# Mixture of experts with channels on the partitions: x weighted per expert, experts summed in PSUM, block transposes on VectorE

**Trace summary.** One profiled execution on the slowest core, in us unless ns is written; L12 is line 12 of the kernel. 1 busy time (PEld: TensorE's weight loads), 2 busy tenths in 40 slices (PEclk: granted clock), 3 DMA queues, 4 the chain that ended last, 5 costly groups with the idle time before them and its releaser, 6 DMA issues. The chain is left out here.

```text
span 868.8 us, 18625 instructions
## 1 busy us (share of the span) xinstructions
PE 700.4 (81%) x7722; PEld 443.1 (51%) x7722; DVE 716.4 (82%) x938; ACT 368.2 (42%) x585; POOL 496.6 (57%) x279
## 2 busy tenths in 40 slices
PE   7887877689967468888888888888888887787696
PEld 3554554346645235555555555555555554456363
DVE  3998987682240099999999999999999999964998
ACT  3220001246625755565555555555555554411000
POOL 5000000000010189999999999999999999940133
PEclk9999998889979869999999999999999999997799
DMA  4000000000002557779777867787888787800001
GB/s 168 5 5 4 5 4 3 2 1 2 0 2 71 123 129 205 200 208 231 196 203 204 232 198 202 205 229 197 207 203 230 196 207 198 200 2 1 0 25 31
DMA packets 35381, 102.76 MB, mean 118 GB/s; under 512 B 7072, under 2 KB 9248, under 8 KB 35296
## 3 DMA queue, kind: packets, MB, share of 16 engines
q1 hardware_dynamic: 35072, 100.71, 44.3%
q0 software_dynamic: 224, 0.85, 0.2%
HBM read 98.00 MB, written 3.54 MB: 117 GB/s over the span
## 5 line engine op out<-in xcount | busy, mean ns | idle before, releaser
L574 POOL TENSOR_TENSOR ring<-ring,big 128x1152 f32<-128x1152 f32 x74 | 193.8, 2632 | 4.0 <-DVE ring L964 3.8
L187 PE MATMUL banks<-ring,main_params 128*128 128x288 f32 x592 | 174.5, 424 | 0.6 <-POOL ring L574 0.6
L746 ACT ACTIVATE big<-big,small 128x576 f32<-128x576 f32 x192 | 142.5, 765 | 30.4 <-DVE ring L964 15.8
L964 DVE TENSOR_TENSOR_SCAN ring<-big,banks 128x576 f32<-128x576 f32 x111 | 146.0, 1337 | 1.9 <-ACT big L746 0.5
L952 DVE TENSOR_TENSOR banks<-banks,big 128x576 f32<-128x576 f32 x192 | 141.1, 742 | 2.1 <-POOL big L560 1.6
L550 POOL COPY big<-normed 128x288 f32<-128x288 f32 x8 | 3.0, 432 | 241.7 <-DVE normed L442 241.7
L1246 PE MATMUL banks<-big,selectors 96*128 96x512 bf16 x192 | 73.0, 391 | 69.0 <-DVE ring L964 40.2
L187 PEld LDWEIGHTS banks<-ring,main_params 128*128 128x128 f32 x592 | 105.6, 192 | 36.4 <-issue 4.3
L376 PE MATMUL banks<-big 32*32 32x288 f32 x3712 | 96.0, 422 | 22.1 <-issue 18.1
L574 POOL TENSOR_TENSOR normed<-normed,big 128x1152 f32<-128x1152 f32 x36 | 94.5, 2632 | 0.3 <-DVE normed L964 0.3
L818 DVE SCALAR_TENSOR_TENSOR big<-big 128x288 f32<-128x288 f32 x216 | 93.6, 512 | 0.0
(11 more groups left out here) (172 smaller groups left out, 1149.2 us busy)
## 6 DMA issues: line engine op xcount, KB each, us to landing
big<-bc_rows SPq DMA_DIRECT2D x256, 288.0 KB, 4.4
big<-bc_rows SPq DMA_DIRECT2D x128, 144.0 KB, 4.4
bc_rows<-big SPq DMA_DIRECT2D x16, 144.0 KB, 3.4
residual<-x_in SPq DMA_DIRECT2D x2, 576.0 KB, 5.9
out<-big SPq DMA_DIRECT2D x2, 512.0 KB, 3.0
main_params<-main_in SPq DMA_DIRECT2D x1, 895.0 KB, 8.8
big<-front_in POOLq DMA_DIRECT2D x1, 574.5 KB, 5.9
experts<-experts_in SPq DMA_DIRECT2D x1, 512.0 KB, 9.2
```

Of the source, the lines that this page charges most:

```text
L187: last = nc.tensor.matmul(PS[rows, 2 * p + a, 0:HALF], lhsT, rhs[:, bass.ds(at + a * HALF, HALF)], start=start, stop=stop, skip_group_chec ...
L574: nc.gpsimd.tensor_tensor(slots, slots, CT[k % 5], ALU.mult).then_inc(weighted, 1)
L746: nc.scalar.activation(out, DT[b % 3], ACT.Exp, scale=ANEG[:, s:s + 1]).then_inc(decay_set, 1)
L964: nc.vector.tensor_tensor_scan(slot, DECAY[m % 3], place, 0.0, ALU.mult, ALU.add).then_inc(scanned, 1)
```

**Timings so far.**

- time, median of 3 runs (lowest to highest): 873.36 us (869.04 to 874.23)
- the profiled execution's own time: 870.64 us
- span of the profiled execution: 868.8 us
- TensorE / VectorE / ScalarE / GpSimd busy, share of span: 81% / 82% / 42% / 57%
- TensorE granted clock, mean: 0.953
- 780 to 819 us of the span: layer norm, logits, router's weights
- 819 to 866.3 us: experts; the last VectorE instruction ends at 866.3 us
- out stores: 2, of 512 KB on average, 3.0 us from issue to landing

**Task.**

```python
def _L1_ffn_ref(x, router_w, router_b, expert_w, expert_b):
    router_probs = jax.nn.softmax(x @ router_w + router_b, axis=-1)
    top_p, top_i = jax.lax.top_k(router_probs, K)          # K = 2 of E = 8
    top_p = top_p / jnp.sum(top_p, axis=-1, keepdims=True)
    expert_out = jnp.einsum('bnd,edc->bnec', x, expert_w) + expert_b
    gathered = jnp.take_along_axis(expert_out, top_i[..., None], axis=2)
    return jnp.einsum('bnk,bnkc->bnc', top_p, gathered)
...
t = _to_tokens(x)
t = t + _L1_ffn_ref(_ln_t(t), L1_ffn_router_w, L1_ffn_router_b, L1_ffn_expert_w, L1_ffn_expert_b)
```

**Modification.** The layout with channels on the partitions is kept to the end. The router's logits are matmuls with the router's weights stationary, taken from the centred x before it is scaled, and VectorE's 32 x 32 block transposes put the tokens of each block on the partitions; the reciprocal standard deviation is turned the same way and multiplied into the logits and, later, into the weights. The probabilities are no longer normalised over 8 experts: exp of the difference to the largest is used, and the sum over the chosen two. The weights are transposed back, spread over the 32 channels of each group by a selector matmul (K = 32) into PSUM, and VectorE multiplies them with x into XW for each of 2 halves x 8 experts. Sixteen 32 x 32 strips per expert accumulate the 8 experts' products in PSUM over the experts, with the bias as four more matmuls per half. At the end VectorE adds the residual and transposes the 32 x 32 blocks, and 16 stores write the result. The six instructions for the bias's bf16 parts and GpSimd's sums are gone. The expert parameters that are loaded grow from 512 KB to 896 KB, the main ones shrink by 256 KB.

```diff
@@ -519,13 +490,15 @@
                 if n >= 0 and n % DS == DS - 1 and n // DS + PREPARED < B:
                     store_rows(n // DS + PREPARED)
 
-            out_v = out.rearrange("(g p i) c -> p g (i c)", g=GROUPS, p=TOK)
-            yt_v = YT.rearrange("p (g r) -> p g r", g=GROUPS)
-            for m in range(0, BANKS_XT, 2):
-                here = slice(XT * m * C, min(XT * (m + 2), TI) * C)
-                sp.wait_ge(yt_set, min(m + 2, BANKS_XT))
-                sp.dma_start(out_v[:, :, here], yt_v[:, :, here]).then_inc(stored, 16)
-            sp.wait_ge(stored, 16 * ((BANKS_XT + 1) // 2))
+            out_v = out.rearrange("(g j a r i) c -> a g r j (i c)", g=GROUPS, j=J, a=2, i=RUN)
+            for a in range(2):
+                for v in range(2):
+                    js = slice(2 * v, 2 * v + 2)
+                    sp.wait_ge(turned_y, 2 * a + v + 1)
+                    for g in range(GROUPS):
+                        rows = YT[a][C * g:C * (g + 1), :].rearrange("p (j x) -> p j x", j=J)
+                        sp.dma_start(out_v[a, g, :, js, :], rows[:, js, :]).then_inc(stored, 16)
+            sp.wait_ge(stored, 16 * 4 * GROUPS)
 
 
         @block.gpsimd
...
@@ -762,9 +724,17 @@
                 if m // DS + 1 < B and 4 <= m % DS < 8:
                     softplus(m // DS + 1, m % DS - 4)
 
-            ln_act(act, 4, 2)
+            bring_table(ACT.Sqrt, 4)
+            for a in range(2):
+                act.wait_ge(ln_cent, 2 * 4 + a + 1)
+                nc.scalar.activation(halves(SQ, a), quad(a), ACT.Square).then_inc(ln_sq, 1)
+            act.wait_ge(ln_var, 4 + 1)
+            nc.scalar.activation(STD4, PS[:, 0, 0:SPAN], ACT.Sqrt, bias=EPS[:, 2:3]).then_inc(ln_std, 1)
+            bring_table(ACT.Exp, 9)
             act.wait_ge(lg_sub, 1)
-            nc.scalar.activation(LG, LG, ACT.Exp).then_inc(lg_exp, 1)
+            nc.scalar.activation(PR, LG, ACT.Exp).then_inc(lg_exp, 1)
+            act.wait_ge(lg_second, 1)
+            nc.scalar.activation(DROW[:, 0:NT], MROW[:, NT:2 * NT], ACT.Exp).then_inc(lg_exp, 1)
 
 
...
@@ -987,7 +941,10 @@
                     if d == 1:
                         dve.wait_ge(x3_part, j + 1)
                     nc.vector.tensor_tensor(img(X, j), pair(p), img(X, j), ALU.add).then_inc(x3_set if d else x3_part, 1)
-            ln_dve(dve, 4, XN)
+
+            for a in range(2):
+                dve.wait_ge(ln_sq, 2 * 4 + a + 1)
+                nc.vector.tensor_copy(halves(XN, a), quad(a)).then_inc(ln_copy, 1)
...
+            second, share = DROW[:, 0:NT], DROW[:, NT:2 * NT]
             lstep(nc.vector.memset(RST, 1.0))
             lstep(nc.vector.memset(t3(RST)[:, :, 0:1], 0.0))
-            dve.wait_ge(lg_mm, 1)
+            for a in range(2):
+                dve.wait_ge(lg_mm, a + 1)
+                lstep(nc.vector.transpose(LG[:, a * HALF:(a + 1) * HALF], PS[:, 1 + 2 * a, 0:HALF]))
+            dve.wait_ge(ln_std, 4 + 1)
+            lstep(nc.vector.transpose(STDT, STD4))
+            by_token = STDT.rearrange("p (b r) -> p b r", r=32)[:, :, 0:SPANS * J].rearrange("p b (q j) -> p q b j", j=J)
+            lstep(nc.vector.reciprocal(rstd.rearrange("p (q b j) -> p q b j", q=SPANS, j=J), by_token))
+            lstep(nc.vector.tensor_tensor(t3(LG), t3(LG), over(rstd), ALU.mult))
+            lstep(nc.vector.tensor_tensor(t3(LG), t3(LG), par("rb").unsqueeze(1).to_broadcast([128, NT, EX]), ALU.add))
             lstep(nc.vector.tensor_reduce(m, t3(LG), AX.X, ALU.max))
             nc.vector.tensor_tensor(t3(LG), t3(LG), over(m), ALU.subtract).then_inc(lg_sub, 1)
-            dve.wait_ge(lg_exp, 1)
-            lstep(nc.vector.tensor_reduce(m, t3(LG), AX.X, ALU.add))
-            lstep(nc.vector.reciprocal(m, m))
-            lstep(nc.vector.tensor_tensor(t3(PR), t3(LG), over(m), ALU.mult))
-
-            def first_largest(probs, sel, best):
-                lstep(nc.vector.tensor_reduce(best, t3(probs), AX.X, ALU.max))
-                lstep(nc.vector.tensor_tensor(t3(sel), t3(probs), over(best), ALU.is_equal))
-
+            dve.wait_ge(lg_sub, 1)
+
+            def first_marked(sel):
                 lstep(nc.vector.tensor_tensor_scan(CNT, RST, sel, 0.0, ALU.mult, ALU.add))
                 lstep(nc.vector.scalar_tensor_tensor(out=sel, in0=CNT, scalar=1.0, in1=sel,
                                                      op0=ALU.is_equal, op1=ALU.mult))
 
-            first_largest(PR, S1, m)
-            m2 = MROW[:, NT:2 * NT]
-            lstep(nc.vector.scalar_tensor_tensor(out=LG, in0=S1, scalar=-2.0, in1=PR,
-                                                 op0=ALU.mult, op1=ALU.add))
-            first_largest(LG, S2, m2)
+            lstep(nc.vector.tensor_scalar(S1, LG, 0.0, None, ALU.is_equal))
+            first_marked(S1)
+            dve.wait_ge(lg_exp, 1)
+            lstep(nc.vector.scalar_tensor_tensor(out=LG, in0=S1, scalar=-1e30, in1=LG, op0=ALU.mult, op1=ALU.add))
+            nc.vector.tensor_reduce(m2, t3(LG), AX.X, ALU.max).then_inc(lg_second, 1)
+            dve.wait_ge(lg_second, 1)
+            lstep(nc.vector.tensor_tensor(t3(S2), t3(LG), over(m2), ALU.is_equal))
+            first_marked(S2)
             lstep(nc.vector.tensor_tensor(S1, S1, S2, ALU.add))
-            lstep(nc.vector.tensor_tensor(S1, S1, PR, ALU.mult))
-            lstep(nc.vector.tensor_tensor(m, m, m2, ALU.add))
-            lstep(nc.vector.reciprocal(m, m))
...
-                i, h = u // 2, u % 2
-                dve.wait_ge(ex_mm, u + 1)
-                if u >= 6:
-                    wait_sums(dve, u - 5)
-                n = GROUPS * i + 2 * h
-                wts = t3(PR)[:, n:n + 2, :].unsqueeze(3).to_broadcast([TOK, 2, EX, C])
-                nc.vector.tensor_tensor(PROD[u % 6].rearrange("p (t e c) -> p t e c", t=2, e=EX),
...
-                if u >= 1 and u - 1 not in POOL_SUMS:
-                    add_experts(dve, u - 1)
-                if i >= 1 and i % XT == 1 and h == 1 and i > 1:
-                    finish_tiles(dve, i // XT - 1)
-            add_experts(dve, 2 * TI - 1)
-            finish_tiles(dve, BANKS_XT - 1)
+            lstep(nc.vector.tensor_tensor(PR, S1, PR, ALU.mult))
+            dve.wait_ge(lg_exp, 2)
+            lstep(nc.vector.tensor_scalar(share, second, 1.0, None, ALU.add))
+            lstep(nc.vector.reciprocal(share, share))
+            lstep(nc.vector.tensor_tensor(both_scale, share, rstd, ALU.mult))
+            lstep(nc.vector.tensor_tensor(t3(S1), t3(PR), over(both_scale), ALU.mult))
+            nc.vector.transpose(WT, S1).then_inc(turned_w, 1)
+
+            def weigh_x(k, u):
+                a, e = UNITS[k]
+                gs = slice(2 * u, 2 * u + 2)
+                dve.wait_ge(w_spread, 2 * k + u + 1)
+                if k >= 3:
+                    dve.wait_ge(ex_mm, k - 2)
+                nc.vector.tensor_tensor(XW[k % 3].rearrange("p (g t) -> p g t", g=GROUPS)[:, gs, :], PS[:, gs, 0:HALF],
+                                        halves(XN, a)[:, gs, :], ALU.mult).then_inc(weighed_x, 1)
+
+            def sum_y(a, v):
+                js = slice(2 * v, 2 * v + 2)
+                dve.wait_ge(ex_mm, EX * (a + 1))
+                nc.vector.tensor_tensor(YC[a].rearrange("p (j t) -> p j t", j=J)[:, js, :],
+                                        PS[:, 4 + 2 * v:6 + 2 * v, 0:HALF], halves(X, a)[:, js, :],
+                                        ALU.add).then_inc(summed_y, 1)
+
+            def turn_y(a, v):
+                js = slice(2 * v, 2 * v + 2)
+                dve.wait_ge(summed_y, 2 * a + v + 1)
+                runs = YC[a].rearrange("p (j r i) -> p j i r", j=J, i=RUN)
+                nc.vector.transpose(YT[a].rearrange("p (j i c) -> p j i c", j=J, i=RUN)[:, js], runs[:, js]).then_inc(turned_y, 1)
+
+            for k in range(len(UNITS)):
+                for u in range(2):
+                    weigh_x(k, u)
+                if k == 2:
+                    nc.vector.tensor_tensor(t3(S2), t3(PR), over(share), ALU.mult).then_inc(weights_set, 1)
+                    dve.wait_ge(weights_set, 1)
+                    nc.vector.transpose(WB, S2).then_inc(turned_b, 1)
+                if k == EX:
+                    sum_y(0, 0)
+                    sum_y(0, 1)
+                if k in (EX + 1, EX + 2):
+                    turn_y(0, k - EX - 1)
+            for v in range(2):
+                sum_y(1, v)
+                turn_y(1, v)
 
 
@@ -1292,34 +1275,65 @@
                             last = nc.tensor.matmul(PS[C * g:C * (g + 1), 2 * p + a, 0:HALF], par("outw")[r, :],
                                                     y[:, a * HALF:(a + 1) * HALF], start=True, stop=True)
                     last.then_inc(out_mm, 1)
-            ln_pe(pe, 4, X, lambda a: pe.wait_ge(x3_set, J))
-
-            pe.wait_ge(ln_out, 2 * 4 + 2)
-
-            for i in range(TI):
-                last = nc.tensor.matmul(PS[:, i // (TI // 2), i % (TI // 2) * GROUPS * EX:(i % (TI // 2) + 1) * GROUPS * EX],
```

(161 more changed lines are left out.)

**Predicted.** VectorE was taken to set the order after the residual, with TensorE and VectorE about level in the new loop. Gains of 15 us before the loop and 13 in it, less 1 for stores, made 27: 846 us, range 836 to 857.

**After the run.** Faster: a run takes 1.6% less time than it did.

The changed kernel takes 857.97 us (median of 4 runs, 852.86 to 865.57) against 872.25 us for the kernel before in the same comparison (869.04 to 874.23): ratio 0.984, 95% interval 0.9802 to 0.9877. It is faster by about 14 us, half of the 27 us that were forecast, and 1 us outside the range of 836 to 857 us. The profiled execution took 857.83 us with a span of 856.0 us.

What follows compares the result with a forecast made beforehand.

Steps and rivals of the forecast that it cites:

- the stores: End of the kernel: the many small stores were to cost about 1 us more.
- The bias instructions at 187 us: Ahead of a serial recurrence: their removal was given no gain.
- The stretch before the loop: From complete residual at 780 us to usable weights near 804 us: 15 us earlier, by dropped steps on VectorE's dependent chain.
- VectorE's work in the loop: Expert loop: sums vanish; 32 multiplies, 24.1 us, and ten further passes, 7.6 us, make 31.7 us.
- The loop's length: Expert loop to the end of VectorE's work: 34.5 us against 47.4, 13 us less, both engines needing about the same.
- TensorE's term: Expert loop: spreads and strip sets at 0.83 us each, 26.5 us, plus biases, 31.5 us in all.
- The biases: Bias matmuls in the expert loop: some 5 us, counted within TensorE's sum.
- The rival: Expert loop, from the experiments: handing over one set of spread banks sets the pace, 2 us and more per unit; no chance given.
- the strongest way to no gain: Expert loop: TensorE's clock sits at 1.2 GHz throughout, its 31.5 us become 63, giving 875 us.

**Why the prediction was half right.**

The direction and the place of one half of the gain were right; the size of the other half was wrong. Of the 27 us forecast, 15 were to come before the first multiply of the expert loop, 13 from the loop, and 1 was to be lost at the stores. The profiles show 13.2, 0.4 and 1.0 us. The bias instructions at 187 us, which are gone, were given nothing, and the residual was complete only 0.2 us earlier.

- **The stretch before the loop: right.** From the complete residual to the first multiply it went from 38.80 to 25.60 us. VectorE's first maximum of the logits starts at 790.91 instead of 802.78 us, so nearly 12 us of this are the route to the logits: the centred x goes straight to the router's matmuls, and the spreading of the standard deviation, the multiply behind it and the 36 token-wise logit matmuls of 8.3 us are gone. The terms of the forecast hold one by one: 8.3 us until VectorE has the standard deviation (7.5 forecast), 15.8 us of VectorE passes (15.5), and 1.5 us for the first spread of the weights (1), which ran at 1.2 GHz.
- **VectorE's work in the loop: right.** Forecast 31.7 us, busy 31.2 of 46.95 us. A transpose was priced like any pass of its size, 0.76 us. The two of the weights took 0.78 us, the four of the result, which read and write with strides, 1.20 us each; the multiplies at 0.71 us apiece where two follow each other (1.42 us a pair) made up for it.
- **The loop's length: the wrong step.** The prediction took TensorE and VectorE to need about 31.5 us each in the loop and added 3 for their waits: 34.5 us, against 46.95 measured. The step that failed is TensorE's term: 31.5 us forecast, 41.06 us busy, 9.6 of the 12.4 us that the loop is too long. The other 2.9 us are the waits, 5.9 us instead of 3, of which 4.0 are VectorE's last adds and transposes behind TensorE's last matmul. The term was priced from a set of 16 strips (32 x 32 matmuls) at 0.83 us, a row of block one at nearly full clock, and that price was also taken for a set of four spreads. At 2.4 GHz it holds for each set alone (0.77 us for the strips, 0.77 for four spreads issued together), and with idle matmuls in the loop, which kept the clock at 0.96 on average, TensorE's own work was 30.7 us. But for 25.6 of the 46.95 us the granted clock was 0.50, and there the same sets take 1.28 and 1.36 us. So TensorE became the bound, and VectorE waited 14.6 us of the loop for spreads.
- **The biases.** They were counted as 5 us of TensorE's sum, as if they ran beside VectorE. They stand in the same queue ahead of the next spreads, so VectorE stops: 3.2 and 2.7 us of wait. With the bias matmuls left out the loop took 40.7 us instead of 46.95, and the kernel 852.96 us (847.89 to 855.06). By the starts of the multiplies, about 4 of these 6 us are the biases themselves, the rest a second stretch at 1.2 GHz that this run did not have: an estimate from one profiled execution of each.

The main cause of the measured outcome, outright: the change shortened the way to the first multiply by 13.2 us, and in the loop it only exchanged the bound, from VectorE's 47.29 us to TensorE's 41.06 us, so that the loop stayed at 47 us. That TensorE's work holds the loop up was shown by taking it away. With the spreads in bf16, one record per matmul for two, and the same hand-over of the banks, the loop took 41.1 us; with the biases left out too, 36.5 us, 2 us from the forecast, and the kernel 848.33 us (847.44 to 848.73), below every time of the changed kernel.

The rival was that the single set of spread banks, handed to and fro between the engines, paces the loop at 2 us and more per unit (one expert of one half of the tokens, 16 in all), whatever TensorE's matmuls take. In that form it fell: with bf16 spreads and no biases a unit took 1.6 to 1.9 us on the same banks, at 1.2 GHz throughout, where VectorE had no other passes. But the hand-over is not free. At 2.4 GHz it splits the four spreads of about every second unit, 0.77 us together, into two pairs that take 1.42 us. In the run without biases a unit took 1.90 us there, although spreads and strips issued back to back start 0.7 us apart, 1.4 us for both, and VectorE's two multiplies take 1.42 us. So some 0.5 us of a unit are the hand-over's part at that clock, an estimate; a second set of banks was not tried.

The share of the clock alone is an estimate too: in the run without biases a unit takes 2.65 us at 1.2 GHz and 1.90 us at 2.4 GHz, 0.75 us more, and in the changed kernel some 10 of the 16 ran at 1.2 GHz, so about 7.5 of the 12.4 us that the loop is too long. No run held the clock without putting other work into TensorE's queue. The prediction had named the lower clock as the strongest way to no gain, but as an all-or-nothing case of 875 us; it came for half the loop.

What makes the clock fall in this loop stays open. With idle matmuls ahead of the loop it fell 1.7 us into the loop, although TensorE had been busy 13.49 of the 14.09 us before; it then stayed at 0.50 over 10.1 us in which the records show TensorE busy throughout. With three full-height bf16 matmuls of zeros ahead of most sets of strips it stayed at 1.00 for 34.6 us. That the small float32 strips as such bring it down is not borne out: in block one of the kernel before, from 20 to 140 us, TensorE ran nothing but 32 x 32 float32 strips of the same form, busy 97 of the 120 us, and the granted clock was 1.00.

**What to carry to other kernels.**

When work moves from VectorE to TensorE, price TensorE's new work at both levels of the clock, and ask which engine is the bound at the lower one: here the sum was 31 us at 2.4 GHz, level with VectorE, and 41 us as granted. Work in an in-order queue hides behind another engine only if that engine has finished input in hand; with one set of banks, about 4 of the 5 us of eight bias matmuls stood in the loop. Where two engines' sums come out equal, add what cannot overlap: with the spreads in bf16 the sums were 31.6 and 30.7 us and the loop 41.1 us, as two sets of biases and the passes behind the last matmul stood alone.

**What the runs showed of the hardware.**

- Row groups run side by side: at 1.2 GHz two bf16 spreads of 32 rows took 0.42 us and four 0.43 us. In float32 at 2.4 GHz four spreads issued together took 0.77 us, but 1.42 us when the hand-over split them into two pairs. The Trainium skill, "TensorE: Matmul & The Clock Gate", section "Why this matters for your kernels", says that a small-K matmul alone takes as long as one of full height and that the gain comes from tiles running concurrently. The trace agrees on the second point, with the numbers above: two spreads that wait for each other as a pair lose about half of that gain. No run here times one spread alone against a matmul of full height.
- A bias matmul of 128 rows and 288 columns in float32 is two records; four of them took 4.13 us in the run with spreads in bf16, with the clock at 0.50 for all but the last 0.3 us, and 2.21 us at 2.4 GHz in the run with idle matmuls in the loop.
- VectorE's 32 x 32 block transpose of 128 x 576 float32 took 0.78 us on contiguous data, where a multiply of that size takes 0.76 us, and 1.20 us with the strides of the result.
- The times of the changed kernel spread more than those of the kernel before, 852.86 to 865.57 us over 4 runs against 869.04 to 874.23 us. The run with spreads in bf16 and no biases, whose loop ran at 0.50 throughout in the profiled execution, spread from 847.44 to 848.73 us. That the moments at which the clock rises and falls make the spread is argued, not shown: the mean granted clock was 0.951 in the fastest run of the changed kernel and 0.937 in the slowest, but 0.938 and 0.947 in two that took the same time.
